# A graph-attention layer on one core: row blocks loaded and split by other engines, and two stores issued later

## The chip, the cores and the metric

The kernel runs on one core of one Trainium2 chip. The metric is the device time of one execution in microseconds (us), the median of several runs.

## What is computed

One layer of masked self-attention with a feed-forward block over 4096 rows of 512 numbers, in fp32:

```python
mask = adj + eye(n)                                # 4096 x 4096, int
q, k, v = (h @ W.T + b).reshape(n, 8, 64)          # three projections
scores = einsum('nhd,mhd->hnm', q, k) / 8
scores = where(mask == 0, -1e9, scores)
ctx = einsum('hnm,mhd->nhd', softmax(scores), v)
h1 = layer_norm(h + ctx @ Wo.T + bo)
h2 = layer_norm(h1 + relu(h1 @ W1.T + b1) @ W2.T + b2)
```

## The kernel before

The kernel has three stages, one after the other. `project_and_list` computes q, k and v and, at the same time, reads the adjacency matrix and makes lists of the keys that each block of 64 rows really needs; `attend` runs over these lists; `feed_forward` does the rest. The change touches the first stage alone.

**The projection.** The 4096 rows are cut into NG = 8 groups of G = 512. A group's rows lie in `x[g % 2]`, 1 MB, so there are two buffers. The matmuls take fp32 numbers as two rounded parts: `split(g)` on ScalarE (ACT) writes the high part `x_high`, and the low part is `x_low = x - x_high`, one subtraction of 128x2048 elements. PE then does 12 chunks per group: 4 for q (one bank of `q_ps` each, 2 banks), then 8 for k and v in turn (`kv_ps`, 4 banks). ACT empties every bank into `q[g % 2]` and `kv[g % 2]`, and issues the store of each to DRAM (`q_tab`, 1 MB; `kv_tab`, 2 MB). In ACT's program `split(g + 1)` stands between group g's q part and its k and v part.

**The adjacency matrix.** It comes in T = 64 tiles of 1 MB, one for each 64 rows, through ADJ = 4 buffers. SP issues the load of tile t once VectorE (DVE) has counted up `flag_done` for tile t - 4. DVE packs each tile into bits (`add_own`, `pack`: five steps, L471 to L481); after each eight tiles it does `marks(n)` and, a little later, `starts(n)`, which give GpSimd (POOL) its work: `scatter(n)`, eight indirect DMAs into `cell_tab`. PE takes part with two small matmuls (`sums(n)`, before chunk 10(n+1)+4, the last before chunk 83), and six times at chunks 86 to 93 (`items`). After the last scatter has landed, SP loads the cells back, and DVE works out the lists (`decode`, 83 steps in a row), for which it also waits for the last of PE's `items`.

**Who loads and subtracts.** For the first two groups ACT issues the load and DVE does the subtraction. For groups 2 to 7 both are POOL's, in this order in its queue:

```python
for g in range(2, NG):
    load(g)            # waits for group g - 2's matmuls
    split(g)           # waits for x_high, then the subtraction
    if g < NG - 1:
        scatter(g - 2)
    if g == NG - 2:
        scatter(g - 1)
```

DMAs of one issuing engine go through one queue: q1 is SP's, q10 is ACT's, q0 is POOL's. What stands in one group's order is written out by hand; nothing is scheduled by a tool.

Of the kernel before, what the change touches and what calls it, by code (L numbers as in the profile page):

```python
# [5 lines left out]
F32 = mybir.dt.float32  # L6
# [6 lines left out]
ALU = mybir.AluOpType  # L13
# [3 lines left out]
P = 128  # L17
# [7 lines left out]
CD = D // P  # L25
# [3 lines left out]
T = N // QT  # L29
HP = H // 2  # L30
VW = 2 * DK + 1
KVW = D + HP * VW

G = 512
NG = N // G
TG = G // P
TQ = G // QT
# [35 lines left out]
def wait_alone(engine, passed, *waits):  # L73

    for semaphore, value in waits:
        engine.wait_ge(semaphore, value)
        engine.sem_inc(passed, 1)


def project_and_list(nc, a, q_tab, kv_tab, cell_tab, rec_tab, it_tile, it_reset, it_last, rounds, early, zero):  # L80
# [10 lines left out]
    with ExitStack() as ctx:  # L91
        sb = lambda name, shape, dt=F32: ctx.enter_context(nc.sbuf_tensor(f"qkv_{name}", shape, dt))
        sem = lambda name: ctx.enter_context(nc.semaphore(f"qkv_{name}"))
        ps = lambda name, shape: ctx.enter_context(nc.psum_tensor(f"qkv_{name}", shape, F32))

        with ExitStack() as loaded:
            raw = lambda name, cols: loaded.enter_context(nc.sbuf_tensor(f"qkv_{name}", [P, CD, cols], F32))
            w = [raw(f"w_{n}", D) for n in "qkv"]
            x = [raw(f"x_{b}", G) for b in range(2)]
        w_low = [sb(f"w_low_{n}", [P, CD, D], F32R) for n in "qkv"]  # L100
        x_low = [sb(f"x_low_{b}", [P, CD, G], F32R) for b in range(2)]
        w_high = [sb(f"w_high_{n}", [P, CD, D], F32R) for n in "qkv"]
        x_high = [sb(f"x_high_{b}", [P, CD, G], F32R) for b in range(2)]
# [4 lines left out]
        q = [sb(f"q_{b}", [P, TQ, HP, QT]) for b in range(2)]  # L108
# [7 lines left out]
        ADJ = 4  # L116
# [51 lines left out]
        kv_sum, kv_done = sem("kv_sum"), sem("kv_done")  # L168
        bias_done = sem("bias_done")
        w_high_done, w_low_done = sem("w_high_done"), sem("w_low_done")  # L170
        x_first = [sem(f"x_first_{b}") for b in range(2)]
        x_high_done, x_low_done = sem("x_high_done"), sem("x_low_done")
        adj_in = [sem(f"adj_in_{b}") for b in range(ADJ)]
        own_in = sem("own_in")
# [12 lines left out]
        passed = sem("passed")  # L187
        block = ctx.enter_context(nc.Block())
        CONSTS = ("own", "below", "ident", "dump", "weight", "cell", "iota_item")
        TILES = [(n, min(n + BANK, IMAX)) for n in range(0, IMAX, BANK)]  # L190

        CHUNKS = 3 * CD
        SUMS = {10 * (n + 1) + (4 if n + 1 < NG else 3): n for n in range(NG)}


        PAST = {86: 0, 87: 1, 89: 2, 90: 3, 92: 4, 93: 5}
        PAST_READ = {87: 0, 88: 1, 90: 2, 91: 3, 93: 4, 94: 5}

        @block.sync
        def _(sp):  # L200
            for n, name in enumerate(("wqT", "wkT", "wvT")):
                sp.dma_start(w[n][:, :, :], a[name].rearrange("(c p) o -> p c o", p=P)).then_inc(w_in[n], 16)
            for t in range(T):
                if t >= ADJ:
                    wait_alone(sp, passed, (flag_done, t - ADJ + 1))
                sp.dma_start(adj[:, t % ADJ, :, :], a["adj_tab"][t * N:(t + 1) * N, :].rearrange("(p b) q -> p b q", b=B))\
                    .then_inc(adj_in[t % ADJ], 16)
                if t == ADJ - 1:
                    sp.wait_ge(zeroed, 1)
                    for n in range(4):  # L210
                        sp.dma_start(cell_tab[n * (DUMP // 4):(n + 1) * (DUMP // 4), :].rearrange("(p f) a -> p (f a)", p=P),
                                     q[1][:, :, :, :].rearrange("p t c q -> p (t c q)")[:, 0:FILL // 2]).then_inc(zeros_out, 16)

            sp.wait_ge(bits_done, T)
            sp.dma_start(kv_tab[:, KVW:KVX].bitcast(I32).rearrange("(p b) f -> p b f", b=B),
                         bits[:, :, :, :].rearrange("p b t n -> p b (t n)")).then_inc(bits_out, 16)
            sp.wait_ge(counted, 1)
            sp.wait_ge(scattered, 16 * T)
            count = sp.value_load(blocks[0:1, 0:1], min_val=1, max_val=BLOCKS)
            with sp.Fori(0, count) as k:  # L220
                wait_alone(sp, passed, (cells_free, k + 1))
                sp.dma_start(cells[:, 0:W, :], cell_tab[bass.ds(k * SPAN, SPAN), :].rearrange("(p f) a -> p f a", p=P))\
                    .then_inc(cells_in, 16)
                sp.dma_start(cells[:, W:WIDE, :],
                             cell_tab[bass.ds(k * SPAN + W, SPAN), :].rearrange("(p f) a -> p f a", p=P)[:, 0:CELL, :])\
                    .then_inc(cells_in, 16)
                wait_alone(sp, passed, (rec_done, k + 1))
                sp.dma_start(rec_tab[bass.ds(k * (SPAN // CK), SPAN // CK), :].rearrange("(p f) r -> p (f r)", p=P),
                             rec[:, :, :].rearrange("p f r -> p (f r)")).then_inc(rec_out, 16)
            for b in range(2):  # L230
                sp.wait_ge(q_out[b], 16 * NG // 2)
                sp.wait_ge(kv_out[b], 16 * NG // 2)
            sp.wait_ge(bits_out, 16)

        @block.gpsimd
        def _(pool):
            pool.dma_start(own_half[:, :, :], a["own_half"].rearrange("p (t h) -> p t h", h=2)).then_inc(own_in, 16)
            pool.dma_start(bq[:, :], a["bq"]).then_inc(b_in, 16)
            for row in (0, 32):
                pool.dma_start(bk[row:row + 1, :], a["bk"].rearrange("(a o) -> a o", a=1)).then_inc(b_in, 16)  # L240
            pool.memset(q[1][:, :, :, :], 0.0).then_inc(zeroed, 1)
            for b in range(2):
                for c in range(HP):
                    at = D + c * VW + DK
                    pool.memset(kv[b][:, :, at:at + 1], 1.0).then_inc(zeroed, 1)
            pool.wait_ge(zeros_out, 16 * 4)

            def scatter(n):
                wait_alone(pool, passed, (placed, n + 1))
# [4 lines left out]
            def load(g):  # L254

                wait_alone(pool, passed, (kv_sum, (g - 1) * 2 * TG))
                pool.dma_start(x[g % 2][:, :, :], a["xT"][:, g * G:(g + 1) * G].rearrange("(c p) n -> p c n", p=P))\
                    .then_inc(x_in[g % 2], 16)

            def split(g):  # L260
                b = g % 2
                wait_alone(pool, passed, (x_high_done, g + 1))
                pool.tensor_tensor(x_low[b][:, :, :], x[b][:, :, :], x_high[b][:, :, :].bitcast(F32), ALU.subtract)\
                    .then_inc(x_low_done, 1)

            for g in range(2, NG):
                load(g)
                split(g)
                if g < NG - 1:
                    scatter(g - 2)  # L270
                if g == NG - 2:
                    scatter(g - 1)
            for n in range(NG - 2, NG):
                scatter(n)
            pool.wait_ge(scattered, 16 * T)

# [73 lines left out]
        def _(act):  # L350
            def load(g):
                act.dma_start(x[g % 2][:, :, :], a["xT"][:, g * G:(g + 1) * G].rearrange("(c p) n -> p c n", p=P))\
                    .then_inc(x_first[g], 16)

            load(0)
            load(1)
# [1 line left out]
                act.dma_start(dst[:, :], a[name]).then_inc(c_in, 16)  # L358

            def split(g):  # L360
                if g < 2:
                    act.wait_ge(x_first[g], 16)
                else:
                    act.wait_ge(x_in[g % 2], g // 2 * 16)
# [24 lines left out]
            def group(g):  # L389
# [5 lines left out]
                for c in range(CD):  # L395
# [1 line left out]
                    act.wait_ge(q_sum, g * CD + c + 1)  # L397
                    act.activation(q[b][:, :, c, :], q_ps[:, c % 2, :].rearrange("p (t q) -> p t q", q=QT),
                                   ACT.Identity, bias=bq[:, c:c + 1]).then_inc(q_done, 1)
                act.wait_ge(q_done, (g + 1) * CD)  # L400
                act.dma_start(q_tab[g * TQ * P:(g + 1) * TQ * P, :].rearrange("(t p) f -> p t f", p=P),
                              q[b][:, :, :, :].rearrange("p t c q -> p t (c q)")).then_inc(q_out[b], 16)
                if g and g + 1 < NG:
                    split(g + 1)
                if g >= 2:
# [1 line left out]
                for t in range(TG):  # L407
# [7 lines left out]
                    heads = kv_ps[:, (at + 1) % 4, :].rearrange("p (c j d) -> p c j d", j=2, d=DK)  # L415
                    act.activation(both[:, :, 0:DK], heads[:, :, 0, :], ACT.Copy)
                    act.activation(both[:, :, DK + 1:VW], heads[:, :, 1, :], ACT.Copy).then_inc(kv_done, 1)
                act.wait_ge(kv_done, (g + 1) * 2 * TG)
                act.dma_start(kv_tab[g * G:(g + 1) * G, 0:KVW].rearrange("(t p) f -> p t f", p=P), kv[b][:, :, :]).then_inc(kv_out[b], 16)

            for g in range(NG):
                group(g)
# [13 lines left out]
        def _(dve):  # L436
# [15 lines left out]
            dve.tensor_copy(pick[32:33, :], ones[32:33, :]).then_inc(bias_done, 1)  # L452
            def split(g):

                dve.wait_ge(x_high_done, g + 1)
                dve.tensor_tensor(x_low[g][:, :, :], x[g][:, :, :], x_high[g][:, :, :].bitcast(F32), ALU.subtract)\
                   .then_inc(x_low_done, 1)

            split(0)
# [67 lines left out]
            for n in range(NG):  # L527
                for i in range(TQ):
                    t = n * TQ + i
                    if t >= 2:  # L530
                        add_own(t)
                        pack(t)
                    if n and i == TQ - 2:
                        starts(n - 1)
                marks(n)
# [984 lines left out]
```

## Time and profile before

| | |
|---|---|
| runs | 2048.4, 2050.8, 2056.3 us; median 2050.8 |
| the profiled execution | 2055.0 us, of which the profiled span is 2053.2 us |
| first stage | 0 to 376 us of the span |
| attention | 376 to about 1150 us, and the feed-forward block to the end |
| busy over the span | PE 92%, DVE 64%, ACT 47%, POOL 24% |
| moved by DMA | 336.6 MB, over half of it before 600 us |

The rest of the document reads the first 376 us. A "granted clock" is the share of TensorE's full clock that it had in a stretch: 1.00 is 2.4 GHz, 0.50 is 1.2 GHz. A "DMA share" is the busy share of the 16 DMA engines; it can read slightly over 1.

### The profile page before, as it was taken

How to read it: one execution, taken by the hardware profiler on the slowest of the kernel's cores; microseconds unless marked ns; L12 is line 12 of the kernel's file. 1: busy time of each engine (PE TensorE's matmuls, PEld its weight loads, DVE VectorE, ACT ScalarE, POOL GpSimd, SP SyncE). 2: the span in 40 equal slices, each digit the busy share in tenths (PEclk: the TensorE clock that was granted, in tenths of full speed). 3: DMA queues.
4: the chain of work that ended last, by engine and by line, in shares of the span. 5: the costliest groups of instructions: out<-in, count | busy, mean ns of one | idle time of the engine just before them, and what ended most of it. 6: DMA issues, size and time to landing. Idle time of an engine off the chain costs nothing. (4 is left out here: it accounts for less than half of the span.)

```text
span 2053.2 us, 53820 instructions
## 1 busy us (share of the span) xinstructions
PE 1893.9 (92%) x17562; PEld 1575.3 (77%) x17562; DVE 1312.5 (64%) x3147; ACT 955.8 (47%) x2209; POOL 491.5 (24%) x594
## 2 busy tenths in 40 slices
PE   6999985299999999999999579999999999999997
PEld 5777753177777777777778468888888888888886
DVE  6889965467777777777777565555555555555553
ACT  3222213267777777777778553232232233322222
POOL 0335550244444444444444200000000000000000
PEclk9999998699999999999999879999999999999999
DMA  9999985598887798877777210000000000000000
GB/s 366 373 360 378 362 223 179 202 320 270 268 270 241 237 292 264 265 242 238 233 217 224 59 31 29 30 31 28 28 31 31 31 28 23 31 31 31 31 10 21
DMA packets 176722, 336.57 MB, mean 164 GB/s; under 512 B 52979, under 2 KB 115827, under 8 KB 167968
## 3 DMA queue, kind: packets, MB, share of 16 engines
q0 software_dynamic: 51904, 152.23, 23.3%
q1 hardware_dynamic: 108240, 148.78, 21.6%
q10 hardware_dynamic: 16528, 34.92, 5.1%
q8 instruction: 27, 0.44, 0.1%
q14 instruction: 23, 0.19, 0.0%
HBM read 327.67 MB, written 60.10 MB: 189 GB/s over the span
## 5 line engine op out<-in xcount | busy, mean ns | idle before, releaser
L790 POOL DMA_INDIRECT kv<-kv_tab,att_rec x334 | 336.4, 1007 | 331.9 <-PE att_o_ps L883 139.8
L1191 PE MATMUL ff_hid_ps<-ff_hT,ff_high 128*128 128x256 f32 x2048 | 371.7, 283 | 1.7 <-DVE ff_hT L1340 1.7
L1269 ACT ACTIVATE it_tile<-ff_hid_ps,ff_b 128x256 f32<-128x256 f32 x256 | 107.4, 471 | 477.5 <-PE ff_hid_ps L1191 477.5
L1191 PEld LDWEIGHTS ff_hid_ps<-ff_hT,ff_high 128*128 128x128 f32 x2048 | 321.5, 190 | 9.5 <-DVE ff_hT L1340 2.1
L1207 PE MATMUL ff_w_ps<-ff_high,ff_hid 128*128 128x512 f32 x1024 | 323.2, 396 | 0.0
L911 ACT ACTIVATE att_kT<-att_tr_ps 128x512 f32<-128x512 f32 x330 | 200.6, 608 | 206.9 <-PE att_tr_ps L836 206.9
L1191 PE MATMUL ff_hid_ps<-ff_hT,rest_w1T 128*128 128x256 f32 x1024 | 288.7, 282 | 0.0
L836 PE MATMUL att_tr_ps<-att_ident,kv 128*128 128x128 f32 x1320 | 215.4, 286 | 69.6 <-DMA kv<-kv_tab,att_rec 66.0
L1388 DVE TENSOR_TENSOR ff_hid<-it_tile,ff_hid 128x512 fp32r<-128x512 f32 x128 | 88.6, 692 | 287.1 <-ACT ff_hid L1272 281.9
L924 ACT ACTIVATE att_s<-att_s_ps,att_negm 128x256 f32<-128x256 f32 x652 | 259.1, 509 | 0.0
L988 DVE TENSOR_REDUCE att_gmax<-att_s_ps 128x4 f32<-128x1024 f32 x164 | 200.6, 1223 | 67.3 <-ACT att_s L924 49.2
L836 PEld LDWEIGHTS att_tr_ps<-att_ident,kv 128*128 128x128 f32 x1320 | 139.4, 142 | 98.9 <-DMA kv<-kv_tab,att_rec 53.4
L883 PEld LDWEIGHTS att_o_ps<-kv,att_pT 128*64 128x64 f32 x5184 | 165.0, 138 | 62.7 <-issue 62.7
L1207 PEld LDWEIGHTS ff_w_ps<-ff_high,ff_hid 128*128 128x128 f32 x1024 | 184.6, 188 | 36.4
L1207 PE MATMUL ff_w_ps<-rest_w2T,ff_hid 128*128 128x512 f32 x512 | 202.3, 395 | 0.0
L1191 PEld LDWEIGHTS ff_hid_ps<-ff_hT,rest_w1T 128*128 128x128 f32 x1024 | 194.3, 190 | 0.0
L883 PE MATMUL att_o_ps<-kv,att_pT 128*64 128x65 f32 x5184 | 187.5, 225 | 0.0
L858 PE MATMUL att_s_ps<-att_kT,att_qT 64*64 64x256 f32 x2624 | 181.2, 392 | 0.0
L932 ACT ACTIVATE att_pT<-att_pT_ps 128x512 f32<-128x512 f32 x324 | 175.3, 599 | 0.0
L869 PE MATMUL att_pT_ps<-att_ident,att_s 128*128 128x128 f32 x1296 | 168.2, 273 | 0.2
L869 PEld LDWEIGHTS att_pT_ps<-att_ident,att_s 128*128 128x128 f32 x1296 | 146.5, 141 | 0.6 <-ACT att_s L924 0.6
L858 PEld LDWEIGHTS att_s_ps<-att_kT,att_qT 64*64 64x64 f32 x2624 | 84.9, 133 | 55.7 <-issue 35.4
(202 smaller groups left out, 2626.8 us busy)
## 6 DMA issues: line engine op xcount, KB each, us to landing
qkv_adj<-in_adj_tab SPq DMA_DIRECT2D x64, 1024.0 KB, 11.2
att_qT<-q_tab SPq DMA_DIRECT2D x165, 128.0 KB
ctx_items<-att_orun SPq DMA_DIRECT2D x162, 130.0 KB
kv_tab<-qkv_kv ACTq DMA_DIRECT2D x8, 2056.0 KB, 21.6
ff_cx<-ctx_items SPq DMA_DIRECT2D x64, 130.0 KB, 2.7
q_tab<-qkv_q ACTq DMA_DIRECT2D x8, 1024.0 KB, 22.5
it_reset<-in_x SPq DMA_DIRECT2D x16, 512.0 KB, 3.3
out_rows<-ff_h SPq DMA_DIRECT2D x16, 512.0 KB, 2.8
```

Of the source, the lines that this page charges most:

```text
L790: return pool.indirect_dma_start(out=out, out_offset=None, in_=src, in_offset=bass.IndirectOffsetOnAxis(ap=index.bitcast(U32), axis=0), ** ...
L836: mm = pe.transpose(tr_ps[:, n * P:(n + 1) * P], kv[it.b][:, c, at:at + P], ident[:, :])
L858: mm = pe.matmul(s_ps[to, r, j, u * KEYS:(u + 1) * KEYS], qT[it.b % R3][of, c, :], kT[r][of, c, :], start=False, stop=True, tile_position= ...
L869: mm = pe.transpose(pT_ps[:, j, n * P:(n + 1) * P], s[it.b % R2][:, m, c * P:(c + 1) * P], ident[:, :])
L883: mm = pe.matmul(values_of(j * HB + u)[to, :], pT[:, j, u * CK + c, to], kv[it.b][:, c, at:at + DK + 1], start=c == 0, stop=c == CK - 1, t ...
L911: act.activation(kT[it.b % R2][:, u * HB:(u + 1) * HB, :].rearrange("p c k -> p (c k)"), tr_ps[:, :], ACT.Copy)\
L924: ins = act.activation(s[it.b % R2][:, m, :], s_ps[:, it.b % R2, j, u * KEYS:(u + 1) * KEYS], ACT.Exp, bias=negm[it.b][:, m:m + 1], scale= ...
L932: act.activation(pT[:, j, :, :].rearrange("p c q -> p (c q)"), pT_ps[:, j, :], ACT.Copy).then_inc(pT_read, 1)
L988: dve.tensor_reduce(gmax[it.b][:, :], s_ps[:, it.b % R2, :, :].rearrange("p j (u k) -> p (j u) k", k=KEYS), AX.X, ALU.max)\
L1191: mm = pe.matmul(hid_ps[:, n % 2, j * RF:(j + 1) * RF], part(1, k)[:, i, f * P:(f + 1) * P], hT[l][:, i, :], start=(i, l, k) == todo[0], s ...
L1207: mm = pe.matmul(w2_ps[:, t, :], hid[l][:, n % RING, j * RF + t * P:j * RF + (t + 1) * P], part(2, k)[:, n * FB + j, :], start=start, stop ...
L1269: ins = act.activation(raw[n % 2][:, cols], hid_ps[:, n % 2, cols], ACT.Relu, bias=b1[:, f:f + 1])
```

## The change

ACT issues the loads of all eight groups, DVE subtracts all low parts, and POOL keeps only the scatters. The load of group g + 2 stands at the end of group g in ACT's program, ahead of group g's k and v store. DVE's subtraction for group g stands just before tile 9g. The k and v store of group 5 (`LATE_KV`) and the q store of group 6 (`LATE_Q`) are issued by SP, behind its last adjacency load and ahead of the store of the bits; before the first of them SP waits for tile 61's flags (`flag_done` 62).

```diff
@@ sync
+            sp.wait_ge(flag_done, T - ADJ // 2)
+            sp.wait_ge(kv_done, (LATE_KV + 1) * 2 * TG)
+            sp.dma_start(*kv_rows(LATE_KV)).then_inc(kv_out[LATE_KV % 2], 16)
+            sp.wait_ge(q_done, (LATE_Q + 1) * CD)
+            sp.dma_start(*q_rows(LATE_Q)).then_inc(q_out[LATE_Q % 2], 16)
             sp.wait_ge(bits_done, T)
@@ gpsimd
-            for g in range(2, NG):
-                load(g)
-                split(g)
-                if g < NG - 1:
-                    scatter(g - 2)
-                if g == NG - 2:
-                    scatter(g - 1)
-            for n in range(NG - 2, NG):
+            for n in range(NG):
                 scatter(n)
@@ scalar, in group(g)
-                act.wait_ge(q_done, (g + 1) * CD)
-                act.dma_start(q_tab[...], q[b]).then_inc(q_out[b], 16)
+                if g != LATE_Q:
+                    act.wait_ge(q_done, (g + 1) * CD)
+                    act.dma_start(*q_rows(g)).then_inc(q_out[b], 16)
                 if g and g + 1 < NG:
                     split(g + 1)
...
-                act.wait_ge(kv_done, (g + 1) * 2 * TG)
-                act.dma_start(kv_tab[...], kv[b]).then_inc(kv_out[b], 16)
+                if g + 2 < NG:
+                    load(g + 2)
+                if g != LATE_KV:
+                    act.wait_ge(kv_done, (g + 1) * 2 * TG)
+                    act.dma_start(*kv_rows(g)).then_inc(kv_out[b], 16)
@@ vector
+        SPLITS = {9 * g: g for g in range(2, NG)}
...
                     t = n * TQ + i
+                    if t in SPLITS:
+                        split(SPLITS[t])
                     if t >= 2:
                         add_own(t)
                         pack(t)
```

What stands in ACT's program before, from the end of group 0 to the first k and v step of group 1 (`qkv_kv` and `qkv_q` are the buffers that are stored, `qkv_x_high` is the high part of group 2's rows):

```order
L416 ACTIVATE qkv_kv<-qkv_kv_ps 128x4x64 [waits qkv_kv_sum]
L417 ACTIVATE qkv_kv<-qkv_kv_ps 128x4x64
L419 DMA kv_tab<-qkv_kv 128x4x1028 [waits qkv_kv_done]
L398 ACTIVATE qkv_q<-qkv_q_ps,qkv_bq 128x8x64 [waits qkv_q_sum,qkv_zeros_out]
L398 ACTIVATE qkv_q<-qkv_q_ps,qkv_bq 128x8x64 [waits qkv_q_sum] x3
L401 DMA q_tab<-qkv_q 128x8x256 [waits qkv_q_done]
L365 ACTIVATE qkv_x_high<-qkv_x 128x2048 [waits qkv_x_in_0]
L411 ACTIVATE qkv_kv<-qkv_kv_ps 128x512 [waits qkv_kv_sum]
```

And in the changed kernel, at the same place:

```order
L406 ACTIVATE qkv_kv<-qkv_kv_ps 128x4x64 [waits qkv_kv_sum]
L407 ACTIVATE qkv_kv<-qkv_kv_ps 128x4x64
L345 DMA qkv_x<-in_xT 128x4x512
L413 DMA kv_tab<-qkv_kv 128x4x1028 [waits qkv_kv_done]
L388 ACTIVATE qkv_q<-qkv_q_ps,qkv_bq 128x8x64 [waits qkv_q_sum,qkv_zeros_out]
L388 ACTIVATE qkv_q<-qkv_q_ps,qkv_bq 128x8x64 [waits qkv_q_sum] x3
L392 DMA q_tab<-qkv_q 128x8x256 [waits qkv_q_done]
L355 ACTIVATE qkv_x_high<-qkv_x 128x2048 [waits qkv_x_in_0]
```

The load of group 2's rows (`in_xT`) has come into ACT's queue, between the q store of group 0 and the k and v store of group 0; it waits for nothing.

DVE's program of the changed kernel where tile 17 ends and tile 18 begins (before, the L451 row is not there, and the rest is the same with other line numbers):

```order
L472 TENSOR_SCALAR qkv_flag<-qkv_adj 128x2048 [waits qkv_own_done]
L476 SCALAR_TENSOR_TENSOR qkv_flag<-qkv_flag 128x32x8 [waits qkv_flag_done]
L476 SCALAR_TENSOR_TENSOR qkv_flag<-qkv_flag 128x32x4 [waits qkv_pairs_done]
L476 SCALAR_TENSOR_TENSOR qkv_bits<-qkv_flag 128x32x2 [waits qkv_fours_done]
L451 TENSOR_TENSOR qkv_x_low<-qkv_x,qkv_x_high 128x2048 [waits qkv_x_high_done,qkv_bits_done]
L466 TENSOR_SCALAR qkv_adj<-qkv_adj,qkv_own_half 128x32 [waits qkv_adj_in_2]
```

The subtraction has come between two tiles, with a wait for ACT's high part.

## Rows read from the trace of the kernel before

**Rows 1.** Busy time of each engine by stretch, the groups 1, 2, 5 and 6.

```profile
core 0: us, PE busy (x) PEld busy (x) DVE busy (x) ACT busy (x) POOL busy (x), PEclk, DMA share, GB/s
56.00:92.00 36.00, 36.00 (x157) 28.09 (x155) 30.03 (x70) 9.72 (x18) 10.58 (x6) 1.00 0.96 387
92.00:132.00 40.00, 36.84 (x156) 28.09 (x156) 33.88 (x76) 9.21 (x18) 20.43 (x14) 1.00 0.90 331
...
208.00:245.00 37.00, 36.02 (x153) 27.80 (x152) 34.01 (x78) 9.34 (x18) 17.16 (x10) 1.00 1.02 385
245.00:294.00 49.00, 38.24 (x155) 29.16 (x155) 37.98 (x94) 9.06 (x17) 24.36 (x18) 0.90 0.79 247
```

**Rows 2.** Timelines of PE, DVE, ACT and SP, end of the stage.

```profile
327.55 0.37 PE L301 MATMUL qkv_l_ps<-qkv_adj,qkv_minus 63*128 63x14 f32 x2
...
329.07 0.59 DVE L574 SCALAR_TENSOR_TENSOR qkv_adj<-qkv_adj,qkv_iota_item 128x416 f32<-128x416 f32 x1 [30.62 <-issue]
...
319.67 0.34 SPq L224 DMA_DIRECT2D qkv_adj<-cell_tab  x1
...
349.78 12.22 ACT L431 ACTIVATE kv<-qkv_zeros 128x2312 f32<-128x2312 f32 x6 [12.11 <-issue]
```

**Rows 3.** Timelines: POOL issues group 7's load; ACT and PE wait.

```profile
261.34 0.80 POOL L257 DMA_DIRECT2D qkv_x<-in_xT  x1
...
276.94 1.91 ACT L365 ACTIVATE qkv_x_high<-qkv_x 128x2048 fp32r<-128x2048 f32 x1 [18.64 <-DMA qkv_x<-in_xT]
...
279.38 2.07 PE L341 MATMUL qkv_kv_ps<-qkv_w_high_k,qkv_x_high 128*128 128x512 f32 x4 [9.60 <-ACT qkv_kv L411]
```

**Rows 4.** The subtraction on POOL and on DVE, one DVE step pair twice, DVE's waits.

```profile
L263 POOL TENSOR_TENSOR qkv_x_low<-qkv_x,qkv_x_high x6: 4553/4591/5239, 73.0 to 279.0; 128x2048 fp32r<-128x2048 f32 x6
...
L456 DVE TENSOR_TENSOR qkv_x_low<-qkv_x,qkv_x_high x2: 2292/2292/2293, 12.4 to 29.0; 128x2048 fp32r<-128x2048 f32 x2
...
274.49 0.75 DVE L481 SCALAR_TENSOR_TENSOR qkv_flag<-qkv_flag 128x256 int32<-128x256 int32 x2
...
278.64 5.10 DVE L481 SCALAR_TENSOR_TENSOR qkv_flag<-qkv_flag 128x256 int32<-128x256 int32 x2
...
  DVE qkv_adj L471: 23.4, 13
```

**Rows 5.** DMA queues, 42 to 56 us: packets, MB, share of 16 engines.

```profile
q1 hardware_dynamic: 711, 5.18, 87.7%
q10 hardware_dynamic: 711, 0.73, 14.6%
```

**Rows 6.** Three issues of ACT; under each, its us to landing (DMA view).

```profile
32.36 0.41 ACTq L401 DMA_DIRECT2D q_tab<-qkv_q  x1
...
q_tab<-qkv_q ACTq DMA_DIRECT2D x1, 1024.0 KB, 27.5
...
92.57 0.37 ACTq L419 DMA_DIRECT2D kv_tab<-qkv_kv  x1
...
kv_tab<-qkv_kv ACTq DMA_DIRECT2D x1, 2056.0 KB, 18.7
...
103.97 0.38 ACTq L401 DMA_DIRECT2D q_tab<-qkv_q  x1
...
q_tab<-qkv_q ACTq DMA_DIRECT2D x1, 1024.0 KB, 24.0
```

**Rows 7.** DVE's flags of tiles 18, 45 and 54; ACT and PE, group 2.

```profile
97.01 1.23 DVE L477 TENSOR_SCALAR qkv_flag<-qkv_adj 128x2048 uint8<-128x2048 int32 x1
...
207.32 1.23 DVE L477 TENSOR_SCALAR qkv_flag<-qkv_adj 128x2048 uint8<-128x2048 int32 x1
...
242.26 1.23 DVE L477 TENSOR_SCALAR qkv_flag<-qkv_adj 128x2048 uint8<-128x2048 int32 x1
...
115.55 1.91 ACT L365 ACTIVATE qkv_x_high<-qkv_x 128x2048 fp32r<-128x2048 f32 x1 [11.61 <-DMA qkv_x<-in_xT]
...
118.00 1.20 PE L341 MATMUL qkv_kv_ps<-qkv_w_high_k,qkv_x_high 128*128 128x512 f32 x4 [2.58 <-ACT qkv_kv L411]
```

More of the change, by code:

```diff
@@ L170, in project_and_list @@
         w_high_done, w_low_done = sem("w_high_done"), sem("w_low_done")
-        x_first = [sem(f"x_first_{b}") for b in range(2)]
         x_high_done, x_low_done = sem("x_high_done"), sem("x_low_done")
@@ L197, in project_and_list @@
         PAST_READ = {87: 0, 88: 1, 90: 2, 91: 3, 93: 4, 94: 5}
+        LATE_KV, LATE_Q = NG - 3, NG - 2
+        q_rows = lambda g: (q_tab[g * TQ * P:(g + 1) * TQ * P, :].rearrange("(t p) f -> p t f", p=P),
+                            q[g % 2][:, :, :, :].rearrange("p t c q -> p t (c q)"))
+        kv_rows = lambda g: (kv_tab[g * G:(g + 1) * G, 0:KVW].rearrange("(t p) f -> p t f", p=P), kv[g % 2][:, :, :])
         @block.sync
@@ L252, in scatter @@
                                             in_=word[:, t, :], in_offset=None).then_inc(scattered, 16)
[L254 to L264, printed above, removed]
-            for g in range(2, NG):
-                load(g)
-                split(g)
-                if g < NG - 1:
-                    scatter(g - 2)
-                if g == NG - 2:
-                    scatter(g - 1)
-            for n in range(NG - 2, NG):
+            for n in range(NG):
                 scatter(n)
@@ L352, in load @@
                 act.dma_start(x[g % 2][:, :, :], a["xT"][:, g * G:(g + 1) * G].rearrange("(c p) n -> p c n", p=P))\
-                    .then_inc(x_first[g], 16)
+                    .then_inc(x_in[g % 2], 16)
             load(0)
@@ L360, in split @@
             def split(g):
[L361 to L364, printed above, removed]
+                act.wait_ge(x_in[g % 2], g // 2 * 16 + 16)
                 act.activation(x_high[g % 2][:, :, :], x[g % 2][:, :, :], ACT.Copy).then_inc(x_high_done, 1)
@@ L399, in group @@
                                    ACT.Identity, bias=bq[:, c:c + 1]).then_inc(q_done, 1)
-                act.wait_ge(q_done, (g + 1) * CD)
-                act.dma_start(q_tab[g * TQ * P:(g + 1) * TQ * P, :].rearrange("(t p) f -> p t f", p=P),
-                              q[b][:, :, :, :].rearrange("p t c q -> p t (c q)")).then_inc(q_out[b], 16)
+                if g != LATE_Q:
+                    act.wait_ge(q_done, (g + 1) * CD)
+                    act.dma_start(*q_rows(g)).then_inc(q_out[b], 16)
                 if g and g + 1 < NG:
@@ L417, in group @@
                     act.activation(both[:, :, DK + 1:VW], heads[:, :, 1, :], ACT.Copy).then_inc(kv_done, 1)
-                act.wait_ge(kv_done, (g + 1) * 2 * TG)
-                act.dma_start(kv_tab[g * G:(g + 1) * G, 0:KVW].rearrange("(t p) f -> p t f", p=P), kv[b][:, :, :]).then_inc(kv_out[b], 16)
+                if g + 2 < NG:
[3 more added lines that the diff above has]
+                    act.dma_start(*kv_rows(g)).then_inc(kv_out[b], 16)
             for g in range(NG):
@@ L453, in split @@
             def split(g):
+                b = g % 2
                 dve.wait_ge(x_high_done, g + 1)
-                dve.tensor_tensor(x_low[g][:, :, :], x[g][:, :, :], x_high[g][:, :, :].bitcast(F32), ALU.subtract)\
+                dve.tensor_tensor(x_low[b][:, :, :], x[b][:, :, :], x_high[b][:, :, :].bitcast(F32), ALU.subtract)\
                    .then_inc(x_low_done, 1)
```

## The prediction

> **What bounds the kernel now.** Read the table of stretches first [rows 1]. In group 1 (56 to 92) PE is busy for all of 36.00 us, DVE for 30, and the DMA share is 0.96: three resources are close to full, and a gain on one is soon stopped by the next. A group costs PE 36 us when nothing holds it. Three of the shown groups cost more: 40, 37 and 49 us, of which PE is busy 36.8, 36.0 and 38.2. Group 6 is the bad one.
>
> Then the end of the stage [rows 2]. DVE's chain of list steps starts at 329.07, 1.15 us after PE's last `items` matmul ends (327.55 + 0.37). The cells that it also needs were asked for at 319.67, 9.4 us earlier. So PE's progress sets this start, and everything after it follows: the chain runs to the stage's end at 376. ACT's side chain ends at 362.00 (349.78 + 12.22), which leaves it 14 us of cover, and it starts from PE's end, so it moves with PE. A microsecond that PE gains before 327 is one off the kernel, up to those 9.4 us of cover on the scatter side, which itself follows DVE.
>
> Why group 6 is long [rows 3]: POOL, busy with 16 scatters, issues group 7's load only at 261.34. It lands 15.6 us later, ACT has waited 18.64 us for it, its evictions are late, all four banks fill, and PE stands for 9.60 us. PE's clock is 0.90 in this stretch [rows 1].
>
> **The change part by part.**
>
> Subtraction. Six on POOL at 4.59 us become six on DVE at 2.29 us [rows 4]: 13.7 us more work for DVE. But POOL's last one starts at 279.03 and DVE's pair of steps that takes 0.75 us at 274.49 takes 5.10 us at 278.64 [rows 4]: 4.35 us lost, and each of the six has such a step beside it. Six times 4.35 is 26 us at most given back, so DVE gains up to 12 us net. From tile 45 to tile 54 it needs 242.26 - 207.32 = 34.9 us [rows 7], with one stall in it; without the stall and with the subtraction 32.9 us per nine tiles. That is 3 us under PE's 36, so DVE keeps up, if DMA feeds it.
>
> First subtraction. It now stands before tile 18. Tile 18's first step ended at 97.01, so DVE got there at about 96.6 [rows 7]; without the one stall before it, 92.5 to 93.5, plus 2.3 is 95.7. PE is ready for group 2 at 92. That costs PE 3 to 4 us once, since POOL had done it long before.
>
> The load's queue. This is the part that decides. Two queues that both have work take turns packet by packet: 711 packets of q1 and 711 of q10 in 14 us [rows 5], 5.91 MB, or 422 GB/s. So whatever stands in ACT's queue waits one 8 KB adjacency packet (5.18 MB / 711 is 7.3 KB mean) for each of its own. And one queue serves in order: the k and v store issued at 92.57 lands at 111.3, the q store issued at 103.97 lands at 128.0, 16.7 us behind it [rows 6]. Until now the row loads went by POOL's queue, past these stores. Now they stand among them. With adjacency work always there, at 422 GB/s: a row load is 512 packets of 2 KB with 512 of 8 KB, 5.2 MB, 12.4 us; a k and v store 6.3 MB, 14.9 us; a q store 1024 packets of 1 KB with as many of 8 KB, 9.4 MB, 22.4 us. These three make 49.7 us per group, far over 36. If on the other hand only nine adjacency tiles come in a group, the whole traffic is 13.6 MB, at 385 to 387 GB/s [rows 1] 35.3 us, just under 36. So the queue falls behind as long as adjacency runs ahead, until DVE waits before tile 9g and stops asking for tiles; from then on both go at PE's pace.
>
> Step by step. The q store of group 0 lands at 32.36 + 27.5 = 59.9 [rows 6]. Group 2's rows come next: 72.3, in time. Then k and v of group 0 (87.2), q of group 1 (109.6 at most), group 3's rows: 122. Before, they were there at 115.55 [rows 7]. The banks run full at 115.4 when group 2 starts at 92 (118.00 - 2.58), now at 119; ACT has the high part at about 125, and PE idles 6 us instead of 2.6. From the resumption at 118.00 to the group's end at 132 [rows 1] PE took 14 us, so group 2 ends at 139: 7 us late. Group 4's rows stand behind k and v of group 1 and q of group 2: between 60 and their landing the engines move seven transfers of ACT's queue (9.4 MB) and 30 tiles (31.5 MB), 40.9 MB: at 422 GB/s 157, at 387 GB/s 165.6. I take 163. Group 3 would have its banks full at 139 + 24 = 163 and ends at 178 (139 + 36 + 3). From there groups 4, 5 and 6 at 36 us, with 0.3 us each for small waits (an estimate from the 36.02 of 37 in group 5 [rows 1]): group 6 ends at 178 + 3 x 36.3 = 287. Before: 294. So PE is 7 us earlier at its last group: the 9.6 us stall and the late issue are gone, but half of it was paid in groups 2 and 3.
>
> The two stores. Group 5's k and v and group 6's q are 3.15 MB, 8.2 us of the DMA engines at 385 GB/s, moved from before 280 behind the last adjacency load. In ACT's queue they stood behind group 7's rows, so their going does not bring these forward; it brings the last tiles. ACT's wait for the store of group 5 before group 7's k and v: SP issues it when tile 61 is done, near 265, and even with the 18.7 us of [rows 6] it is there at 284, while group 7's k and v start at 287 + 11. No cost; if that cover were gone, PE would stop four banks later. SP's bits store stands behind both and has until 376.
>
> Moving POOL's load out makes scatters start when their counts are ready. They are off the path by 9.4 us, and gain.
>
> Sum, by groups: the first subtraction +3.7; group 2 takes 43.3 us instead of 40, +3.3; groups 3 and 4 take 75.3 instead of 76 (132 to 208), -0.7; group 5 36.3 instead of 37, -0.7; group 6 36.3 instead of 49, -12.7, of which 9.6 is the stall and some is the slow clock behind it (four matmuls in 2.07 us against 1.20 at 118.00 [rows 3, 7]). Together -7. Against the profiled 2055.0 that is 2048. The profiled execution is 4.2 above the median, so 2043.8, say 2044, on the median's scale.
>
> A page speaks to this. The Trainium skill, DMA: Bandwidth & Descriptors, "Issuing engines are not separate DMA queues", says that DMAs of different issuing engines end on the same 16 engines and interleave, and that issuing from several saves only sequencer time. By that rule the queue change is free, and the result is the first rival's. The rows above agree that the engines are shared, but show that a queue's turn and its order decide when a transfer lands.
>
> **The rivals.**
>
> Free of the queue, faster. Row loads land within 13 us of issue. Speaks for it: q10's packets are small, and DVE pauses after every eight tiles, when ACT's queue goes alone. Against: the landings of 24.0 and 27.5 us of 1 MB stores [rows 6]. Then group 2 starts at 95.7 and group 7 at 95.7 + 5 x 36.3 = 277, 17 us earlier: 2034. The adjacency side allows it: with 8.2 us less traffic, and 7.5 of DVE's 23.4 us of waits [rows 4] in the last tiles.
>
> Slower: ACT's queue stays behind in every group. If it takes 41 us per group and not 36.3 (adjacency keeps its turns, since four tiles are always asked for), the four groups 3 to 6 after 139 end at 303, 9 us late, and with 42.5 us at 309, 15 us late: 2066. It decides from 41.3 us on. Speaks for it the 49.7 us above; against it that nine tiles per group cannot give so many turns.
>
> No effect: gains and losses cancel within 3 us, or the end waits for something else: 2050.
>
> **How the numbers follow.** My forecast (-2 to -10) 0.43; queue free (-12 to -19) 0.30; slower (+9 to +18) 0.17; no effect or a small loss 0.10. The bound for a change that can be told here is 0.5%, 10.3 us: faster 0.33, same 0.51, slower 0.16. The range takes in most of the first rival and half of the second: 2032 to 2059. The likeliest case's own range is 2040 to 2049, and all times here are on the median's scale.
>
> **What would show it.** Right: group 3's rows landing at 120 to 126 with ACT waiting over 15 us and PE idle over 4 us in group 2; group 4's at 157 to 168; no PE stall over 3 us in group 6; DVE waiting for the high part before tiles 45 to 63; no DVE step of over 4 us; the list chain starting at 320 to 326, still right after PE's `items`. Wrong: row loads landing in under 16 us throughout (first rival), or groups 3 to 6 of over 41 us (second), or the chain waiting for the cells rather than for PE.

## The result, and the profile after

| | median us | range | runs |
|---|---|---|---|
| before | 2054.19 | 2048.36 to 2060.11 | 9 |
| changed | 2036.23 | 2029.99 to 2044.42 | 9 |

The ratio is 0.9917, with a 95% interval of 0.9898 to 0.9935: the changed kernel is 0.8% faster, 18 us. The forecast was 7 us, and a time of 2044, with a range from 2032 to 2059, all counted from a median of before of 2050.8 (here it is 3.4 us more). So the sign and the range held. The likeliest case, with its own range of 2040 to 2049, did not, nor did the likeliest class: the whole interval lies beyond 0.5%, and the prediction gave 0.51 to a change within 0.5% and 0.33 to a larger gain. The profiled execution took 2035.1 us, with a span of 2033.3.

The timelines of PE, DVE, ACT and SP at the end of the stage, as in [rows 2]:

```profile
308.93 0.37 PE L294 MATMUL qkv_l_ps<-qkv_adj,qkv_minus 63*128 63x14 f32 x2
...
310.46 0.59 DVE L571 SCALAR_TENSOR_TENSOR qkv_adj<-qkv_adj,qkv_iota_item 128x416 f32<-128x416 f32 x1 [31.35 <-issue]
...
297.75 0.38 SPq L234 DMA_DIRECT2D qkv_adj<-cell_tab  x1
...
331.11 12.22 ACT L425 ACTIVATE kv<-qkv_zeros 128x2312 f32<-128x2312 f32 x6 [12.05 <-issue]
```

The chain of list steps starts at 310.46 and not at 329.07, 18.6 us earlier, and still 1.2 us behind PE's last `items` matmul. Nearly all of the gain is in this number. From the chain's start to the end of the span it is 1722.8 us now and 1724.1 before. In the experiments below this rest lay between 1718.3 and 1728.6 us without any order in it. So the start of the chain is the finer gauge of an edit, but it is one profile for each kernel; the ratios come from many runs and contain the rest. And the one profile of before stands in every difference: in all the comparisons below the chain's start gains as much as the time by the ratio, or up to 7 us more, 3 us in the mean (in `load_behind_store` it loses 4 us less). A start of before that is some 3 us late in its one profile would do this; it is not shown.

ACT's issues of row loads and its high parts, each with what it waited for:

```profile
54.44 0.39 ACTq L345 DMA_DIRECT2D qkv_x<-in_xT  x1
55.12 0.37 ACTq L413 DMA_DIRECT2D kv_tab<-qkv_kv  x1
66.53 0.40 ACTq L392 DMA_DIRECT2D q_tab<-qkv_q  x1
68.72 1.92 ACT L355 ACTIVATE qkv_x_high<-qkv_x 128x2048 fp32r<-128x2048 f32 x1 [2.23 <-DMA qkv_x<-in_xT]
90.24 0.38 ACTq L345 DMA_DIRECT2D qkv_x<-in_xT  x1
...
108.37 1.92 ACT L355 ACTIVATE qkv_x_high<-qkv_x 128x2048 fp32r<-128x2048 f32 x1 [0.48 <-ACT qkv_q L388]
132.14 0.41 ACTq L345 DMA_DIRECT2D qkv_x<-in_xT  x1
...
203.75 0.38 ACTq L345 DMA_DIRECT2D qkv_x<-in_xT  x1
...
239.56 0.38 ACTq L345 DMA_DIRECT2D qkv_x<-in_xT  x1
...
252.72 1.92 ACT L355 ACTIVATE qkv_x_high<-qkv_x 128x2048 fp32r<-128x2048 f32 x1 [1.10 <-DMA qkv_x<-in_xT]
276.47 0.37 ACTq L413 DMA_DIRECT2D kv_tab<-qkv_kv  x1
```

A row load is issued when its group ends on ACT, so the groups can be read off: 1 ends at 90.2, 2 at 132.1, 4 at 203.8, 5 at 239.6, and group 6 just before its store at 276.5. ACT does not wait for group 3's rows at all, where [rows 7] showed 11.61 us; group 7's cost it 1.10 us instead of the 18.64 of [rows 3].

The list of waits of the changed kernel, 50 to 330 us, summed by line (total us, times, longest):

```profile
ACT qkv_x_high L355 <- DMA qkv_x<-in_xT: 15.0, 5, 4.7
...
DVE qkv_adj L466 <- DMA qkv_adj<-in_adj_tab: 10.0, 9, 2.8
...
PE qkv_l_ps L282 <- DVE qkv_x_low L451: 3.7, 1, 3.7
```

The same view of the kernel before:

```profile
ACT qkv_x_high L365 <- DMA qkv_x<-in_xT: 61.2, 6, 18.6
...
DVE qkv_adj L471 <- DMA qkv_adj<-in_adj_tab: 17.9, 11, 3.5
...
PE qkv_kv_ps L341 <- ACT qkv_kv L411: 12.2, 2, 9.6
...
PE qkv_l_ps L289 <- DVEq L494: 4.8, 4, 2.0
```

PE waits for ACT no more. One wait is left to it, 3.7 us for the first subtraction.

DVE's subtraction, all eight (tile view: ns min, median, max):

```profile
L451 DVE TENSOR_TENSOR qkv_x_low<-qkv_x,qkv_x_high x8: 2291/2292/2294, 12.4 to 263.8; 128x2048 fp32r<-128x2048 f32 x8
```

And the stretch from 56 to 240 us of both kernels (columns as in [rows 1]), before and then changed:

```profile
56.00:240.00 184.00, 177.69 (x747) 137.22 (x746) 161.34 (x360) 46.35 (x84) 79.84 (x45) 0.99 0.97 373
```
```profile
56.00:240.00 184.00, 180.28 (x760) 140.08 (x760) 161.35 (x393) 47.67 (x85) 60.95 (x43) 0.99 1.02 389
```

The DMA engines moved 389 GB/s instead of 373. DVE does 393 instructions where it did 360, in the same busy time: the five subtractions of this stretch, 11.5 us, and some steps more were paid for by steps that GpSimd no longer slows.

One caution. Group 0's q store is issued at 30.72 in the changed kernel and at 32.36 before, ahead of anything that the change touches. Of the fourteen profiles of this study three begin this way (30.6 to 30.8), the others at 32.0 to 32.4; the three are both profiles of the changed kernel and that of `load_behind_store`. Whether this is chance or goes with these programs is open. It does not reach the chain, though, for PE then stands the longer for the first subtraction. The first matmul behind that wait, in the changed kernel and in `stores_early`, which begins at 32.06:

```profile
93.92 0.39 PE L282 MATMUL qkv_l_ps<-qkv_cnt,qkv_below 128*128 128x8 f32 x2 [3.72 <-DVE qkv_x_low L451]
```
```profile
93.65 0.60 PE L277 MATMUL qkv_l_ps<-qkv_cnt,qkv_below 128*128 128x8 f32 x2 [2.11 <-DVE qkv_x_low L446]
```

### The profile page after: what moved, and what is told of

The parts are those of the page before. It is cut to its first block and busy times, and to the rows that moved or that the text cites. A ratio compares the mean times of both kernels' runs of the same rounds, so it can differ in the third digit from the quotient of the medians.

```text
span 2033.3 us, 53807 instructions
## 1 busy us (share of the span) xinstructions
PE 1888.9 (93%) x17562; PEld 1572.2 (77%) x17562; DVE 1299.1 (64%) x3153; ACT 957.1 (47%) x2209; POOL 462.0 (23%) x582
## 5 line engine op out<-in xcount | busy, mean ns | idle before, releaser
L263 POOL DMA_INDIRECT cell_tab<-qkv_word,qkv_index x64 | 87.6, 1369 | 194.2 <-DVEq L511 155.8
## 6 DMA issues: line engine op xcount, KB each, us to landing
kv_tab<-qkv_kv ACTq DMA_DIRECT2D x7, 2056.0 KB, 27.4
```

## The experiments

All ratios are to the kernel before on the same chip, with the 95% interval. The last but one column is where the list chain starts in the one profile, and the last is when SP issues the store of the bits, which is when DVE has finished the last tile.

| kernel | ratio | chain | bits |
|---|---|---|---|
| before | 1 | 329.07 | 288.99 |
| changed | 0.9917 [0.9898, 0.9935] | 310.46 | 268.75 |
| changed, again | 0.9912 [0.9891, 0.9932] | 310.53 | 268.65 |
| loads_only | 0.9947 [0.9934, 0.9960] | 313.23 | 271.62 |
| loads_only_2 | 0.9957 [0.9940, 0.9974] | 313.69 | 271.55 |
| subtract_only | 0.9959 [0.9945, 0.9974] | 319.76 | 277.70 |
| late_only | 0.9995 [0.9985, 1.0006] | 325.72 | 280.18 |
| stores_early | 0.9949 [0.9931, 0.9967] | 313.14 | 273.15 |
| stores_early_2 | 0.9934 [0.9912, 0.9955] | 315.48 | 272.46 |
| pool_subtracts | 0.9949 [0.9930, 0.9968] | 315.58 | 272.80 |
| pool_loads_in_time | 0.9952 [0.9937, 0.9967] | 317.88 | 274.65 |
| first_split_early | 0.9916 [0.9889, 0.9943] | 308.60 | 268.57 |
| load_first | 0.9997 [0.9983, 1.0011] | 324.61 | 281.38 |
| load_behind_store | 1.0135 [1.0112, 1.0158] | 353.01 | 309.38 |

**The three parts alone.** `loads_only` has ACT issue the row loads, GpSimd still subtract, and both stores where they were:

```diff
@@ gpsimd
             for g in range(2, NG):
-                load(g)
                 split(g)
@@ scalar, at the end of group(g)
+                if g + 2 < NG:
+                    load(g + 2)
```

> The kernel before, with the row loads of groups 2 to 7 issued by ACT at the end of group g - 2; POOL still subtracts, and all stores stay with ACT. Theory A, late load: what the change won is group 6, where POOL issued group 7's rows only at 261.3 behind 16 scatters. Then this part alone takes most of the gain: PE has no stall over 3 us in group 6, the list chain starts at 315 to 320 instead of 329, the time is 9 to 14 us under before. Theory B, freed DVE: the win is the six stalls of 4.35 us that POOL's subtraction puts on DVE. Then this part alone gives under 4 us. The queue step of my prediction: row loads land over 25 us after issue in the middle groups; if they land within 16 us, that step is wrong without DVE's relief too.

`subtract_only` has DVE subtract and GpSimd still load:

```diff
@@ gpsimd
                 load(g)
-                split(g)
@@ vector
+                    if t in SPLITS:
+                        split(SPLITS[t])
```

> The kernel before, with the subtractions of groups 2 to 7 on DVE before tile 9g; POOL still issues the loads, all stores stay with ACT. Theory A, late load: POOL's load of group 7 still stands behind 16 scatters, is issued at 255 to 261, PE still stalls 6 to 10 us in group 6, the time is within 5 us of before. Theory B, freed DVE: adjacency runs 11 us ahead, the list chain starts at 315 to 320, 9 to 14 us under before. Both: no DVE step over 4 us, PE waits 3 to 4 us at the start of group 2.

`late_only` is the kernel before with the group 5 k and v store and the group 6 q store issued by SP behind the last adjacency load.

> The kernel before, with only the two stores moved to SP behind the last adjacency load. Theory A: group 7's rows are still issued at 261, but with no k and v store and no q store beside them they land in 10 us instead of 15.6, PE's stall in group 6 falls from 9.6 to about 4 us, gain 4 to 6 us. Theory B: gain under 3 us, since DVE waits only 7.5 us in the last tiles and POOL's stall stays.

Measured: -11, -8 and -1 us by the ratios, in the stage -15.8, -9.3 and -3.4. In the stage the first part alone brings most; by the ratios the first two cannot be told apart. `subtract_only` is close to what the freed DVE was expected to bring, though PE's stall stays, so neither theory holds alone.

`loads_only` was run once more on another chip, since its stage had gained 5 us more than its time. It was expected to stay at 0.9945 to 0.996 if later stages take 5 us back, and it did: the stage gains 15.4 us, the ratio says 9. What takes these 5 to 7 us, in the later stages or in the one profile of before, is open.

What holds each kernel is in its waits. In `late_only` GpSimd issues group 7's load at 259.74, as late as before, and PE still stands, 7.63 us where it was 9.60 (its timeline):

```profile
275.88 2.07 PE L351 MATMUL qkv_kv_ps<-qkv_w_high_k,qkv_x_high 128*128 128x512 f32 x4 [7.63 <-ACT qkv_kv L421]
```

In `subtract_only` the load comes at 252.95, GpSimd having less to do, and the stall is 6.23 us. In `loads_only` no matmul waits for ACT, but PE's last count matmul waits for DVE:

```profile
273.44 0.39 PE L286 MATMUL qkv_l_ps<-qkv_cnt,qkv_below 128*128 128x8 f32 x2 [4.08 <-DVEq L493]
```

**Only the late load undone.** The kernel before, with `scatter(5)`, eight of the 16 scatters ahead of group 7's load, moved behind it:

```diff
@@ gpsimd, for g in range(2, NG)
                 load(g)
+                if g == NG - 1:
+                    scatter(g - 2)
                 split(g)
                 if g < NG - 1:
                     scatter(g - 2)
-                if g == NG - 2:
-                    scatter(g - 1)
```

> The kernel before, with one thing changed: POOL issues group 7's row load right after scatter 4, and does scatter 5 between that load and group 7's subtraction. Theory A, late load: the load goes out at 249 to 252 and not at 261, PE's stall in group 6 falls from 9.6 us to 0 to 3 us, the chain starts at 319 to 323, 6 to 10 us under before. Rival: the rows are slow because the DMA engines are full in this stretch (k and v store, q store and the last tiles beside them), so they land in over 20 us, the stall stays over 6 us and the gain is under 3 us.

The load is issued at 246.47 and the 9.60 us stall of [rows 3] is gone. Yet the time is the same (2050.45 us against 2051.04), and PE's timeline shows a new wait, for the counts of DVE's last tiles:

```profile
283.20 0.59 PE L289 MATMUL qkv_l_ps<-qkv_cnt,qkv_below 128*128 128x8 f32 x2 [6.25 <-DVEq L494]
```

The stall that looked like the largest single loss was worth 4.5 us in the stage, and nothing that the total shows; 6 to 10 us had been expected. Behind it stood the tiles, 6 us later than PE.

**One part taken out of the changed kernel.** `pool_subtracts` is the changed kernel with GpSimd subtracting:

> The changed kernel with the subtractions of groups 2 to 7 back on POOL (loads by ACT, two stores late). Theory A, late load: the loads' move is what counts, and the DVE stalls of 4.35 us are hidden under PE's pace: list chain at 311 to 315, within 4 us of the changed kernel. Theory B, freed DVE: the last tiles come 8 to 12 us later, PE waits 6 us or more for the counts at chunk 83, list chain at 317 or later.

`stores_early` is the changed kernel with both stores back in ACT's queue. It ran twice, the second time on another chip:

> The changed kernel with its two late stores back in ACT's queue at their old places; loads by ACT and subtraction by DVE as changed. If the late stores matter to the whole: the last tiles are 6 to 8 us later, PE waits at chunk 83 for the counts, and the time is 4 to 8 us over the changed kernel (gain over before 10 to 14 instead of 18). If PE's own pace is what is left as the bound, under 3 us over the changed kernel, since group 7's rows stand ahead of both stores in the queue.

> The same kernel as stores_early, beside pool_loads_in_time on one chip: chain from about 313 us, ScalarE's waits for rows under 1 us a group in the mean, loads landing in about 10 to 15 us, ratio 0.995 to the kernel before. Theory A expects pool_loads_in_time to equal it, theory C expects it 2 to 6 us ahead in the start of the chain.

And the changed kernel again, beside them:

> The changed kernel itself, beside the three below on one chip, so that they can be compared with it. All theories: list chain starting at 309 to 313, 16 to 20 us under before.

Without GpSimd freed the ratio is 0.9949, with the stores early 0.9949 and 0.9934, against 0.9917 and 0.9912 with all: either part missing costs 4 to 8 us of 18. The first is shown beside the changed kernel on one chip: 2042.6 to 2045.5 us against 2033.8 to 2040.9. `loads_only`, without both, is hardly worse than without one, so they seem to be worth something only together. DVE's waits for tiles, 50 to 330 us, of `loads_only`, `pool_subtracts` and `stores_early` in turn:

```profile
DVE qkv_adj L470 <- DMA qkv_adj<-in_adj_tab: 3.0, 2, 2.1
```
```profile
DVE qkv_adj L475 <- DMA qkv_adj<-in_adj_tab: 1.5, 2, 0.8
```
```profile
DVE qkv_adj L461 <- DMA qkv_adj<-in_adj_tab: 14.9, 8, 4.3
```

While GpSimd subtracts, the tiles are there. In `loads_only` DVE is then the limit, slowed by its neighbour, and PE waits for its last counts. In `pool_subtracts` it is something else, which neither theory had expected: PE stands for ACT in group 6, and waits only 1.5 us for counts.

```profile
265.36 2.07 PE L343 MATMUL qkv_kv_ps<-qkv_w_high_k,qkv_x_high 128*128 128x512 f32 x4 [4.34 <-ACT qkv_kv L410]
```

ACT waits 13.37 us for group 7's rows there. They land 26.8 us after their issue at 236.04, behind a 1 MB q store that took 43.7 us: the lag of ACT's queue that the prediction feared, in a kernel whose DVE hardly ever waits for a tile. In `loads_only` the same two transfers took 9.6 and 21.0 us; what makes the difference is open.

With DVE subtracting by itself it runs into the tiles' landing, 14.9 us of it. The late stores leave 10.0 us of that in the changed kernel and take away PE's wait for the last counts (3.95 us in `stores_early_2`, 1.40 in `stores_early`, none now). Behind the 3.95 us PE's granted clock is 0.81 from 275 to 290 us, where the changed kernel has 1.00. The chain starts 2.7 and 5.0 us later than in the changed kernel. The intervals of the ratios of `stores_early_2` and of the changed kernel overlap. The two runs with the stores early and the two of the changed kernel, each weighted by its interval, give 0.9943 and 0.9915, 6 us apart with an estimated interval of 2 to 10.

**The order in ACT's queue.** The changed kernel with the load behind the k and v store, not ahead of it:

```diff
-                if g + 2 < NG:
-                    load(g + 2)
                 if g != LATE_KV:
                     act.wait_ge(kv_done, (g + 1) * 2 * TG)
                     act.dma_start(*kv_rows(g)).then_inc(kv_out[b], 16)
+                if g + 2 < NG:
+                    load(g + 2)
```

> The changed kernel with the row load of group g + 2 issued behind the k and v store of group g and not ahead of it. If one queue serves in order and shares the engines with the adjacency loads, each row load lands later by the 2 MB in front of it, 12 to 18 us (27 to 32 us after issue); ACT waits 15 to 20 us in each group, PE stalls 4 to 9 us in each of groups 2 to 6, list chain at 325 to 345, 5 to 25 us slower than the changed kernel. If order within a queue does not count, nothing changes (within 3 us).

2080.7 us, 44 more than the changed kernel from the exchange of two neighbouring lines, and far over what was expected. Waits of 50 to 330 us:

```profile
ACT qkv_x_high L355 <- DMA qkv_x<-in_xT: 91.7, 6, 18.9
...
DVE qkv_x_low L451 <- ACT qkv_x_high L355: 41.1, 5, 10.6
...
PE qkv_kv_ps L334 <- ACT qkv_kv L401: 36.9, 5, 9.4
```

ACT's DMAs issued from 50 to 280 us (count, size, median us from issue to landing):

```profile
kv_tab<-qkv_kv ACTq DMA_DIRECT2D x5, 2056.0 KB, 17.9
qkv_x<-in_xT ACTq DMA_DIRECT2D x5, 1024.0 KB, 28.6
```

The same view of the changed kernel, row loads:

```profile
qkv_x<-in_xT ACTq DMA_DIRECT2D x6, 1024.0 KB, 14.5
```

A queue serves in order: behind 2 MB of k and v the rows land after 28.6 us, ahead of them after 14.5. ACT is ready for them some 12 us after the issue (252.72 - 1.10 - 239.56). This kernel shows what the slow rival of the prediction described: its row loads are issued at 55.6, 102.5, 150.1, 190.1, 238.1 and 282.1, 40 to 48 us apart, DVE waits for the high part, and PE stands for ACT up to 9.4 us at a time.

**The queue itself.** What remains is whether ACT's queue is better than GpSimd's. `pool_loads_in_time` has DVE subtract, both stores early, and GpSimd issue each load ahead of the scatters that delayed it (group 3's still goes out at 97.34, 5 us behind the end of group 1), so it differs from `stores_early_2` in the row load's queue and place alone:

```diff
@@ gpsimd
             for g in range(2, NG):
                 load(g)
-                split(g)
-                if g < NG - 1:
-                    scatter(g - 2)
-                if g == NG - 2:
-                    scatter(g - 1)
+                scatter(g - 2)
```

> The kernel with VectorE's subtractions before tile 9g and both late stores where they were, with GpSimd issuing the row loads as before, but ahead of the scatters of the group two earlier, so that no load is late. It differs from stores_early_2 in the queue and the place of the row loads alone. If only the lateness of the issue mattered (theory A), both kernels start the last chain at 313 +- 1 us and take the same time, 2041 to 2043. If the queue matters (theory C: in ScalarE's queue the rows stand ahead of the group's stores, the adjacency shares its turns with one other queue and not with two, and ScalarE's queue has packets whenever the adjacency has none), this one starts its chain at 315 to 319, ScalarE waits 4 to 7 us a group for rows, the row loads take over 17 us to land, and it takes 2043 to 2046.

Its waits, and below them those of `stores_early_2`:

```profile
ACT qkv_x_high L356 <- DMA qkv_x<-in_xT: 26.8, 6, 6.8
DVE qkv_adj L462 <- DMA qkv_adj<-in_adj_tab: 17.0, 11, 3.5
```
```profile
DVE qkv_adj L461 <- DMA qkv_adj<-in_adj_tab: 14.4, 8, 2.7
...
ACT qkv_x_high L350 <- DMA qkv_x<-in_xT: 6.9, 3, 3.9
```

ACT waits 4.5 us a group for its rows and not 1.2, as the theory of the queue had it, though the loads land in 15.6 us in the median, not in over 17; in `stores_early_2` it is 11.7. The banks cover that wait: PE never stands for ACT in either. The chain starts 2.4 us apart, but two profiles of `stores_early` are as far apart (313.14 and 315.48). The medians, beside each other on one chip, are 2042.3 and 2038.5 us; their runs overlap, and so do the ratios, 0.9952 and 0.9934. So the queue moves when rows land; that it moves the time of the kernel is hinted at, not shown. What ACT's issue brings for certain is that no scatter can delay it.

**The first subtraction earlier.** The changed kernel with the subtraction for group 2 before tile 15 and not 18:

```diff
-        SPLITS = {9 * g: g for g in range(2, NG)}
+        SPLITS = {9 * g - 3 * (g == 2): g for g in range(2, NG)}
```

> The changed kernel with DVE's first subtraction (group 2) before tile 15 and not before tile 18; ACT's high part is there at 71 and tile 15 comes at 80. The 3.7 us that PE stands at the start of group 2 go. If PE's pace alone is the bound afterwards, the list chain starts 3 to 4 us earlier than in the changed kernel. If the adjacency side is right behind (DVE waited 1.1 us for PE's count matmuls before the last starts), PE gives 1.5 to 2.5 us of it back at chunk 83.

The 3.7 us wait is gone. Group 2 ends 4.2 us earlier on ACT (127.9 against 132.1) and the chain starts 1.9 us earlier: PE gives the rest back in groups 3 to 6, about as much as was expected if the adjacency side is right behind. The time is the changed kernel's, 2037.5 against 2036.6 us on one chip. If the edit is worth anything, it is less than the intervals tell.

## Why the prediction was half right

Its steps, one by one.

**What sets the end** was right: PE's last `items` matmul, then the chain, in all the kernels.

**The subtraction** was right. From 50 to 290 us no step of DVE over 4 us is left, 33 more instructions fit in the same 161.35 us, and 2.29 us each is what the subtractions cost.

**The first subtraction**, +3.7 us: PE waited 3.72 us, up to 93.92. That the size fits is in part luck, for group 1 had ended 1.8 us early; where it ended at its usual time, in both `stores_early`, the wait was 2.11 and 1.84 us. The prediction had no term for the clock behind it: 0.91 from 92 to 110 us in the changed kernel, 1.00 in `first_split_early`, which has no such wait.

**The queue step** failed, and with it the sum. "Then k and v of group 0 (87.2), q of group 1 (109.6 at most), group 3's rows: 122". The DMAs that ACT issued from 54 to 56 and from 66 to 67 us:

```profile
kv_tab<-qkv_kv ACTq DMA_DIRECT2D x1, 2056.0 KB, 27.4
qkv_x<-in_xT ACTq DMA_DIRECT2D x1, 1024.0 KB, 14.3
```
```profile
q_tab<-qkv_q ACTq DMA_DIRECT2D x1, 1024.0 KB, 25.4
```

Rows at 54.44 + 14.3 = 68.7 (72.3 was predicted) and k and v at 55.12 + 27.4 = 82.5 (87.2): close, if a little early. The q store lands at 66.53 + 25.4 = 91.9, 9.4 us behind k and v and not 22.4. That is the term, 13 us too large. The packets of each queue, in three stretches, 76 to 84, 86 to 88 and 88 to 90 us:

```profile
q1 hardware_dynamic: 398, 2.88, 85.1%
q10 hardware_dynamic: 396, 0.49, 16.6%
```
```profile
q1 hardware_dynamic: 98, 0.79, 92.8%
q10 hardware_dynamic: 96, 0.10, 13.8%
```
```profile
q10 hardware_dynamic: 386, 0.38, 55.3%
q1 hardware_dynamic: 42, 0.21, 45.8%
```

In the first two, ACT's queue gets one packet for each of the adjacency's, as [rows 5] had it. But its packets are already small from 76 us on (0.49 MB in 396): the q store starts on some of the DMA engines while k and v still run on others, and some 290 of its 1024 packets are out when k and v land at 82.5. At the 48 packets a microsecond of these stretches that is 6 of the 13 us. The rest is in the third stretch: the adjacency has run out for a moment, and ACT's queue sends 386 packets of 1 KB in 2 us, over a third of the store. That the gap comes from DVE is inferred from its timeline: it did `marks` from 82.93 to 86.02, between the flags of two tiles, and the next adjacency loads wait for such flags. I had priced the store as if the adjacency always had a packet ready, though the prediction itself says, under the first rival, that DVE pauses after every eight tiles, and its own count of nine tiles per group contradicts it. And I had let each transfer wait for the last byte of the one ahead. Group 3's rows were then issued into a nearly empty queue and landed at 90.24 + 9.3 = 99.5, not at 122.

By groups that gives the difference. The forecast ends them at 92, 139, 214.3 (group 4), 250.6 and 287; measured are 90.2, 132.1, 203.8, 239.6 and some 275.8. Of the 11 us, 1.8 stand at the end of group 1, 5.1 are group 2's, 3.7 are those of groups 3 and 4, and 0.5 group 5's. The 1.8 are no gain of the queue: the early beginning put them there, and the longer wait for the first subtraction, a part of group 2, takes them back. Group 6 took 36.2 us, as forecast. The first rival had put its end at 277 and the time at 2034. Its condition, rows within 13 us of issue, did not hold: they took 9.3 to 16.2 us, and most of that is hidden because ACT needs them only some 12 us after the issue and PE's banks cover the rest. In `loads_only` too, with GpSimd subtracting, they took 15.1 us in the median, so the step was wrong for that kernel as well; only `pool_subtracts` shows the lag, at its end.

The page that the prediction cites, the Trainium skill, DMA: Bandwidth & Descriptors, "Issuing engines are not separate DMA queues", says that DMAs of different issuing engines interleave on the same 16 engines, and by that rule the time would be the first rival's, 2034; the measured 2036 is close to it. The pair `stores_early_2` and `pool_loads_in_time`, whose ratios overlap, does not speak against it. What the order within one queue is worth, 44 us here, is not in that rule.

**The stall of group 6**, counted as 9.6 us and more, was right in the sum, for the changed kernel has it no longer and DVE is in time. As an explanation it would have failed: undone alone it gives nothing that the time shows (`load_first`). The prediction never asked what is late next when only that is mended.

**The two stores** were priced at nothing. They land in 8.6 and 10.7 us behind the last adjacency load and nobody waits for them, as forecast. That they bring the last tiles was seen, but not that PE's last counts wait for those tiles. In the changed kernel that is worth some 6 us by the ratios, with 2 to 10 as the estimated interval; alone nothing that the ratio shows. Without them the forecast of group 6 would not have held: from the issue of group 7's rows to the k and v store of group 6 it is 36.9 us in the changed kernel, 38.4 and 43.8 in the two `stores_early`.

So the mechanism is this. Three things hold the stage at once: rows that come late, DVE slowed by GpSimd's subtractions, and DMA in the last groups. Each hides the next, so the parts alone give 11, 8 and 1 us and together 18. Shown are the order within the queue, the slowed steps of DVE, and the wait behind the stall. That the stores count only when DVE is freed fits the ratios, and is clear of noise only with the repeats taken together.

Open stays how much the choice of the queue adds to its punctual issue. One trace of it is in the adjacency loads: with GpSimd subtracting they land in 10.9 us in the median before and in `load_first`, where the rows go by GpSimd's queue, and in 8.5 and 8.7 in `loads_only` and its repeat, where they stand in ACT's. DVE's waits for tiles fall from 17.9 and 11.1 us to 3.0 in `loads_only`, and it is done with the last tile 10 us earlier than in `load_first`. With DVE subtracting no such difference is seen (10.2 and 10.9 in the two `stores_early`, 10.5 in `pool_loads_in_time`). Why `loads_only` starts its chain about 4 us ahead of `pool_loads_in_time`, which differs also in who subtracts, was not taken apart.

## What to carry to other kernels

Where a transfer has a deadline, put it ahead of the bulk stores in its queue: two lines exchanged were worth 2% here, more than all other parts of the change. Price a queue's delay by when its rival really has packets, which a packet count of a few short stretches shows, and not by its busiest stretch. And before you count a stall as gain, ask what the same engine would wait for next: the 9.6 us stall was worth nothing that the time shows while the last tiles still came 6 us behind it.

## What the runs showed of the hardware

- Two queues with work shared packet by packet, with packets of 1 KB in ACT's (98 and 96 in 2 us) and with some 4 KB (37 and 37 from 66 to 67 us of the changed kernel); as soon as one ran short, the other sent 386 packets of 1 KB in 2 us. By bytes the queue with large packets thus has the larger share, 0.79 MB against 0.10.
- One queue does not finish a transfer on all its engines before it starts the next: 1 KB packets of the q store go out from 76 us on, k and v ahead of it land at 82.5.
- Exchanging a 1 MB load and a 2 MB store in one queue moved the load's landing from 14.5 to 28.6 us in the median. I had expected 5 to 25 us from it in the kernel and measured 44. PE's five stalls, of 2.6 to 9.4 us, come with a slower clock: the mean granted clock from 56 to 240 us was 0.91 in that kernel and 0.99 in the changed one.

```profile
56.00:240.00 184.00, 154.24 (x621) 118.53 (x620) 137.37 (x336) 37.25 (x69) 53.71 (x37) 0.91 0.90 329
```

- The first group may end 1.4 us earlier or later, and the granted clock goes with it: from 24 to 30 us it was 1.00 in the three profiles that begin early, and 0.72 or 0.73 in the other eleven, the kernel before and `stores_early` among them. And two profiles of one kernel differ by 2.3 us at the end of the first stage.
